# 128 free bytes between two groups of on-chip tiles in a two-attention transformer kernel

**Profile.** One profiled execution on the slowest core, in us unless ns is written; L12 is line 12 of the kernel. 1 busy time (PEld: TensorE's weight loads), 2 busy tenths in 40 slices (PEclk: granted clock), 3 DMA queues, 4 the chain that ended last, 5 costly groups with the idle time before them and its releaser, 6 DMA issues. The chain is left out here.

```text
span 3394.7 us, 61446 instructions
## 1 busy us (share of the span) xinstructions
PE 3314.7 (98%) x21584; PEld 2928.1 (86%) x21584; DVE 2270.0 (67%) x5757; ACT 1504.1 (44%) x4136; POOL 1478.5 (44%) x1125
## 2 busy tenths in 40 slices
PE   6899999999999999999999799999999999999997
PEld 5899999999999999999999678888888888888886
DVE  5688888888888888888888744444444444444443
ACT  4566666666666666666666521111111111111110
POOL 1265555555555555555655233333333332222224
PEclk8999999999999999999999899999999999999999
DMA  3122323232222223232232421111111111111110
GB/s 115 44 73 75 77 73 76 70 78 73 73 73 75 74 73 79 69 82 70 73 79 74 122 73 50 50 50 50 49 49 49 49 49 32 39 40 45 41 50 25
DMA packets 521789, 217.49 MB, mean 64 GB/s; under 512 B 385472, under 2 KB 465344, under 8 KB 521536
## 3 DMA queue, kind: packets, MB, share of 16 engines
q1 hardware_dynamic: 521536, 214.24, 23.9%
HBM read 148.14 MB, written 66.06 MB: 63 GB/s over the span
## 5 line engine op out<-in xcount | busy, mean ns | idle before, releaser
L750 PE MATMUL proj_ps<-matrices 128*128 128x256 f32 (+1 forms) x2560 | 805.4, 315 | 7.2 <-DVE matrices L1041 7.1
L752 PE MATMUL proj_ps<-matrices 128*128 128x256 f32 (+1 forms) x2560 | 781.4, 305 | 0.0
L751 PE MATMUL proj_ps<-matrices 128*128 128x256 f32 (+1 forms) x2560 | 781.2, 305 | 0.0
L1480 ACT ACTIVATE hid<-hid_ps,b_c 128x512 f32<-128x512 f32 x256 | 175.9, 687 | 1186.2 <-PE hid_ps L1414 1186.2
L1530 DVE CAST hid_hi<-hid 128x512 fp32r<-128x512 f32 x256 | 151.7, 593 | 763.1 <-ACT hid L1480 763.1
L750 PEld LDWEIGHTS proj_ps<-matrices 128*128 128x128 f32 x2560 | 489.9, 191 | 40.7 <-issue 8.6
L752 PEld LDWEIGHTS proj_ps<-matrices 128*128 128x128 f32 x2560 | 489.7, 191 | 21.7
L751 PEld LDWEIGHTS proj_ps<-matrices 128*128 128x128 f32 x2560 | 490.6, 192 | 15.9
L945 ACT ACTIVATE probs<-quad_ps,neg_max 128x256 f32<-128x256 f32 x1024 | 468.7, 484 | 78.0 <-DVE neg_max L1067 69.1
L1429 PE MATMUL out_ps<-matrices,hid_hi 128*128 128x512 f32 x1024 | 405.6, 396 | 6.5 <-DVE hid_lo L1532 6.5
L1067 DVE CUSTOM_DVE_ANT_0 quad_ps<-quad_ps,mask 128x256 f32<-128x256 f32 x1024 | 402.1, 459 | 13.0 <-POOL mask L665 8.7
(11 more groups left out here) (112 smaller groups left out, 6700.6 us busy)
## 6 DMA issues: line engine op xcount, KB each, us to landing
pe<-x SPq DMA_DIRECT2D x32, 512.0 KB, 3.5
pe_rows<-pe SPq DMA_DIRECT2D x32, 512.0 KB, 2.8
pe_again<-pe_rows SPq DMA_DIRECT2D x32, 512.0 KB, 3.9
node_rows<-rows SPq DMA_DIRECT2D x64, 256.0 KB, 2.6
z_blocks<-node_rows SPq DMA_DIRECT2D x64, 256.0 KB, 4.3
z<-node_rows SPq DMA_DIRECT2D x16, 1024.0 KB, 6.8
xr<-x SPq DMA_DIRECT2D x16, 1024.0 KB, 8.1
out<-xr SPq DMA_DIRECT2D x64, 256.0 KB, 2.0
```

The source lines that it names most:

```text
L750: mm(out, stat_hi, mov_hi, start=first, stop=False)
L751: mm(out, stat_hi, mov_lo, start=False, stop=False)
L752: return mm(out, stat_lo, mov_hi, start=False, stop=last)
```

**Timings so far.**

- median of 3 executions: 3404.39 us (3401.18 to 3404.52)
- the profiled execution: its own time, its span: 3396.5 us, 3394.7 us
- mean granted TensorE clock: 0.988 of full speed
- TensorE (PE) matmuls: busy: 3314.7 us, 98% of the span, 21584 instructions
- TensorE weight loads (PEld): busy: 2928.1 us, 86%, 21584 instructions
- VectorE (DVE), ScalarE (ACT), GpSimd (POOL): busy: 67%, 44%, 44%
- DMA queue of the transfers, share of 16 engines: 23.9%

**Task.**

```python
h = relu(layernorm(x))                                   # x: (32, 256, 512)
edge = ln(attn(lin(h, q1), lin(h, k1), lin(h, v1), adj^T) + h) * g1 + b1
node = ln(attn(lin(h, q2), lin(edge, k2), lin(edge, v2), adj) + h) * g2 + b2
out  = x + ln(node + lin(gelu(lin(node, w1)), w2)) * g3 + b3
# attn: 8 heads of 64; softmax over scores / 8 where the mask is set
# w1: 512 -> 2048, w2: 2048 -> 512
```

**Change tried.** An unused tile is placed behind the last small tile of `Rows`. Its size is what is missing to the next multiple of 2048 bytes (`4 * D`), counted from where the first tile of `Rows` begins. Each tile takes a multiple of 32 bytes; the tiles of `Rows` take 16,384 + 3,072 + 512 + 384 = 20,352 bytes, and 128 are missing to 20,480, so the unused tile has 32 elements of 4 bytes. All tiles behind it move up by 128 bytes in each partition and then lie, within 2048 bytes, at the same offset as the beginning of `matrices`. The tiles of `Rows` and `matrices` stay where they were. No instruction changes but for its addresses.

```diff
+ROW_STEP = 4 * D
...
         def sem(name):
             return ctx.enter_context(nc.semaphore(name))
 
+        start = nc.sbuf_base
 
         place = (nc.sbuf_base + 31) // 32 * 32
         self.z1 = sb("z1", [P, RT, D])
...
         self.row_var, self.row_rstd = sb("row_var", [P, NT]), sb("row_rstd", [P, NT])
         self.gain2_c, self.bias2_c, self.b1_c = sb("gain2_c", [P, DC]), sb("bias2_c", [P, DC]), sb("b1_c", [P, FT])
+
+        sb("between", [P, (nc.sbuf_base - start) % ROW_STEP and (ROW_STEP - (nc.sbuf_base - start) % ROW_STEP) // 4])
```

**Forecast.** The prediction took TensorE to bound both the attention and the feed-forward part. It subtracted about 5 us for the feed-forward matmuls and nothing for the attention: 3404 - 5 = 3399 us, with a range of 3374 to 3412 us.

**Outcome.** Change in run time: -1.1%.

| | before | after |
|---|---|---|
| median | 3404.10 us (4 runs, 3401.18 to 3404.52) | 3367.12 us (4 runs, 3366.18 to 3369.18) |
| profiled execution: time, span | 3396.5 us, 3394.7 us | 3366.2 us, 3364.4 us |
| mean granted TensorE clock | 0.988 | 0.989 |

The ratio after / before is 0.9894 (95% interval 0.9877 to 0.9911): 37 us faster, outside the forecast range. The profiled execution of before is the fastest seen of that kernel, so the traces differ by only 30.3 us.

What follows compares the result with a forecast made beforehand.

Steps and rivals of the forecast that it cites:

- What bounds the kernel: Attention and feed-forward part: TensorE bounds both, busy 1591 of 1600 us and all of 40 us; only faster matmul streaming helps.
- No gain in the attention: Attention, 256-column matmuls: 119.4 ns inside the weights' region against 120.0 ns behind the pad, so nothing was counted.
- The discount to one fifth: Feed-forward matmuls: only one fifth of the possible 24 us counted, about 5 us, since other engines' traffic and result banks differ.
- The size of the term: Feed-forward part: 229.9 ns against 226 ns per 512-column matmul; 3.9 ns on 6144 matmuls would give 24 us back.
- The rival on the slow side: Whole kernel: equal offsets make streams meet more often, 1 ns on some 21,600 matmuls, about 3426 us; chance of slower 0.13.

**Why the prediction was wrong.**

The prediction was 3399 us, in a range of 3374 to 3412 us, and it gave a time within 0.2% of the old one the best chance (0.46, against 0.41 for faster). The kernel took 3367.1 us, 37 us or 1.1% less than before.

**What made the kernel faster.** In the feed-forward part each matmul of 512 columns reads one operand from the weights' tile and one from a tile behind the pad. With the two tiles 128 bytes apart (within 2048) such a matmul starts every 232.0 ns, with them in step (equal offsets within 2048) every 226.7 ns, and 6144 x 5.3 ns is 32.6 us of the 37 us measured. With the 128 bytes put into the feed-forward part alone the kernel took 3366.1 us against 3402.7 us, the whole gain; with everything moved up by 128 bytes together, so that the tiles had their new addresses but not their new distance, it took 3401.9 us, while matmuls of 512 columns with both operands in the moved weights' region kept their 226 ns. Distances of 256, 512 and 1024 bytes were as fast as 0 (3366.5 and 3365.6 us), distances of -64 and +128 were slow (3399.5 us). So equal offsets within 2048 were more than enough: every distance run that is a multiple of 256 bytes was fast, and the three that were not were slow. Which of the two reads of the matmul waits, and why, stays open.

**What bounds the kernel: right.** The prediction said that TensorE bounds both parts and that only a faster matmul stream could move the end. PE is busy for all of the 640 us windows before and after, and the engine's idle time before the feed-forward matmuls did not fall (11.0 us before, 12.1 after). When only the stationary parts of the second product were moved, that product alone became faster (226.7 ns between its last nine starts, 233.3 ns for the untouched first product) and the kernel took 3387.1 us, 15.7 us or over two fifths of the gain.

**No gain in the attention: right.** The attention did 12,409 matmuls in 1500 us before and 12,414 after. The reason given was weak, since it rested on a pair that the change left in step (below); the 256-column matmuls whose distance did change kept their pace.

**The discount to one fifth: wrong, and the step that failed.** The prediction saw that matmuls of 512 columns inside the weights' region started every 226 ns while those of the feed-forward part were slower, named a gain of 24 us if the offset explained it all, and then counted one fifth, 5 us. The runs show that the offset explained all of that difference in pace, which is worth 32.6 us. Both reasons for the discount failed. The first was that matmuls of 256 columns take 119.4 ns inside the region and 120.0 ns on tiles behind the pad, "almost nothing for an offset". But that compares two pairs that were both in step: the probabilities and values of those matmuls both lie behind the pad, and moving both by 128 bytes leaves their distance at 0. The trace of before does hold 256-column matmuls at a distance of -128, those of the second attention, whose values lie in `matrices`. They keep 120.0 ns, and 120.0 ns again after, when they are in step. So that size shows no cost at all and could not speak for 512 columns; the like-for-like rows, 512 against 512 columns, were the ones to trust. The second reason was other engines' traffic and the result banks. With `z`, `xr`, `z_t` and `hid`, which the other engines use, left in their places, the moved product still reached 226.7 ns, and the result banks were the same in every kernel.

**The size of the term: too small by a quarter.** The pace of before was taken as 229.9 ns, from 174 matmuls counted in a window of 40 us. A matmul there lasts about 395 ns and the next starts after 232, so nearly two of the counted ones only reach in over an edge. The same slip over 640 us is under a tenth of a per cent. Start to start the pace is 232.0 ns, and the term would have been 5.3 ns and not 3.9. Even without the discount the sum would have been 3404 - 24 = 3380 us, inside the range but 13 us too high.

**The rival on the slow side: fallen.** The prediction feared that streams in step would meet at one place more often and cost 1 ns on each matmul, for about 3426 us. The runs show the opposite: in step is the fast case.

**What stays open.** The medians differ by 37.0 us, the two profiled executions by 30.3. Executions of before range from 3396.5 us (the profiled one) to 3404.5. The kernel with everything moved together had the same distance of -128 and ran at 233.0 ns (2748 counted matmuls in 640 us, less the two at the edges) where the profiled execution of before ran at 232.0; 1.0 ns on 6144 matmuls is 6 us. That before runs at that pace in most of its executions would explain the rest, but it was only argued: no slower execution of it was traced.

**What to carry to other kernels.**

Where long matmuls run back to back, read the distance from start to start, not the busy share, and compare it between matmuls of the same column count whose operands come from different tiles; a few ns more on one kind is worth a look at the tiles' addresses. In this kernel it was enough that the stationary and the moving tile lie a multiple of 256 bytes apart, which costs less than 256 bytes of padding; small tiles of 8 to 64 bytes placed between large ones can undo it unnoticed. A row can only speak for the effect of a change if the change alters what the row depends on: work out the distance of its own two tiles before using it. To count a pace over a window, take one of many hundred instructions or subtract those that overlap its edges.

**What the runs showed of the hardware.**

- The distance in bytes between the two operand tiles of a matmul changes its pace. With 512 columns of 4 bytes, at a granted clock of 1.00 (the 2.4 GHz level): 226.7 ns at distances of 0, 256, 512 and 1024 bytes, 231.7 to 233.3 ns at -128, -64 and +128. The runs do not tell apart whether the moving stream meets the load of the next weights or its own. The Trainium skill ("SBUF — State Buffer", section "A bandwidth-pool intuition that's wrong (but worth ruling out)") lists for the weight load a second, independent read port and calls contention structural (a port lock or a starved descriptor generator). It names no cost that depends on addresses; the runs show one of about 5 ns.
- The Trainium skill ("TensorE: Matmul & The Clock Gate", section "Back-to-back issue gap") gives N / 2.4 + 2.5 ns for the isolated gap, 215.8 ns for N = 512, and for a stream of weight loads and matmuls about 131 ns. Neither was seen here: no stretch of matmuls with 512 columns, fp32r operands and a weight load for each ran at less than 226 ns a matmul.
- Matmuls of 256 columns showed no such cost. Values in `matrices` and probabilities behind the pad, 7 starts apart: 0.84 us, 120.0 ns, before (distance -128) and the same after (distance 0):

```profile
1017.35 0.28 PE L844 MATMUL heads_ps<-probs_t_hi,matrices 128*128 128x256 f32 x1
...
1018.19 0.28 PE L845 MATMUL heads_ps<-probs_t_lo,matrices 128*128 128x256 f32 x1
```

```profile
1016.30 0.28 PE L848 MATMUL heads_ps<-probs_t_hi,matrices 128*128 128x256 f32 x1
...
1017.14 0.28 PE L849 MATMUL heads_ps<-probs_t_lo,matrices 128*128 128x256 f32 x1
```

- A pair in step can need a few starts to settle: with only the stationary parts of the second product moved, that product followed a slow first one, ran at 230 ns for three starts and at 226.7 ns from then on.
